# Attention layer of a four-layer graph network: layer-norm sums kept in the output's buffer, one square root for two graphs, the join in three parts, and three copies issued one unit later

**Profiler page.** How to read it: one execution, slowest core, us unless ns; L and a number is a source line. 1 busy time by engine, 2 the same in 40 slices (tenths; PEclk the granted TensorE clock), 3 DMA queues, 4 the chain that set the end, 5 groups by cost and what they waited for, 6 DMA issues and landing times. The chain is left out here.

```text
span 4871.9 us, 89987 instructions
## 1 busy us (share of the span) xinstructions
PE 3810.9 (78%) x27514; PEld 2547.0 (52%) x27514; DVE 3226.9 (66%) x13802; ACT 1267.9 (26%) x4340; POOL 1296.9 (27%) x5439
## 2 busy tenths in 40 slices
PE   6549999999999999999999998999100006778887
PEld 2248888877777666666664444444000004445554
DVE  3555555555555555567778999999999982236665
ACT  1212222222222232333332212222000000117776
POOL 0025555556566666663331000000000000000000
PEclk8769999999999999999999999999555558999999
DMA  1000000000000000000000000000000000000000
GB/s 37 25 21 2 2 2 2 2 2 2 2 2 2 2 1 2 2 2 1 1 1 1 1 0 0 1 1 1 0 0 0 0 8 0 3 2 8 9 9 12
DMA packets 29966, 20.66 MB, mean 4 GB/s; under 512 B 2673, under 2 KB 28785, under 8 KB 29553
## 3 DMA queue, kind: packets, MB, share of 16 engines
q1 hardware_dynamic: 29552, 15.80, 1.1%
HBM read 11.61 MB, written 4.19 MB: 3 GB/s over the span
## 5 line engine op out<-in xcount | busy, mean ns | idle before, releaser
L314 PE MATMUL bank<-below,ones 128*128 128x320 f32 (+2 forms) x1274 | 517.7, 488 | 0.0
L203 PEld LDWEIGHTS bank<-QX,v_col 128*128 128x128 f32 x2550 | 323.4, 189 | 311.6 <-DVE QX L504 293.3
L908 PE MATMUL bank<-junk,fm 128*128 128x512 f32 x1024 | 460.3, 592 | 0.0
L1937 PE MATMUL bank<-stats,ones 128*128 128x1 f32 x2 | 0.6, 347 | 565.4 <-DVE stats L1265 565.4
L203 PE MATMUL bank<-PW 128*128 128x128 f32 (+13 forms) x2978 | 437.3, 281 | 1.2 <-DVE PW L534 0.4
L203 PE MATMUL bank<-QX,v_col 128*128 128x128 f32 x2550 | 413.1, 292 | 20.3 <-ACT v_col L289 5.4
L203 PEld LDWEIGHTS bank<-PW 128*128 128x128 f32 x2978 | 381.6, 190 | 48.8 <-DVE PW L534 44.4
L203 PE MATMUL bank<-sc,ones 128*128 128x128 f32 x1532 | 333.1, 299 | 34.6 <-ACT arena L276 24.0
L331 PE MATMUL bank<-X,arena 128*2 128x128 f32 x7392 | 320.4, 274 | 21.1 <-DVE X L551 8.0
L478 DVE RECIPROCAL sc<-bank 128x1 f32<-128x1 f32 x383 | 64.5, 169 | 395.0 <-PE bank L203 395.0
L908 PEld LDWEIGHTS bank<-junk,fm 128*128 128x128 f32 x1024 | 194.6, 190 | 244.9 <-issue 244.9
(11 more groups left out here) (475 smaller groups left out, 8902.5 us busy)
## 6 DMA issues: line engine op xcount, KB each, us to landing
xs<-in_x SPq DMA_DIRECT2D x32, 256.0 KB, 2.9
out_dram<-arena SPq DMA_DIRECT2D x16, 256.0 KB, 2.3
adj<-in_adj SPq DMA_DIRECT2D x1, 1024.0 KB, 5.7
junk<-in_level_masks SPq DMA_DIRECT2D x1, 896.0 KB, 4.5
arena<-in_L_gnn_alpha_train SPq DMA_DIRECT2D x1, 256.0 KB, 2.6
arena<-in_L_gnn_b SPq DMA_DIRECT2D x4, 64.0 KB, 5.3
arena<-in_L_gnn_W SPq DMA_DIRECT2D x1, 192.0 KB, 2.3
w1raw<-in_L_gnn_W SPq DMA_DIRECT2D x1, 128.0 KB, 5.0
```

The costliest lines, as they stand in the source:

```text
L203: return e.matmul(o, weights, m, **kw)
L314: e.matmul(bank[7][:, 0:width], ones[:, :], below[:, 0, 0:width], start=True, stop=True)
L908: mm = e.matmul(bank[4 + k][:, :], hN[:, k, t, :], BT[:, t, :], start=False, stop=(t == T - 1))
L1937: e.matmul(bc[:, 0:1], ones[:, :], stats[:, 0:1], start=True, stop=True).then_inc(s_lm, 1)
```

**Old kernel.**

- time, median of 3 runs: 4876.49 us (4872.52 to 4882.77)
- profiled execution: 4874.1 us, its span 4871.9 us
- mean granted TensorE clock: 0.903 of full
- TensorE busy over the span: 3810.9 us (78%)
- VectorE busy: 3226.9 us (66%)
- ScalarE busy: 1267.9 us (26%)
- GpSimd busy: 1296.9 us (27%)

**Computes.**

```python
qkv = (h @ W).reshape(Bn, Nn, 3, H, HEAD_DIM).transpose(2, 0, 3, 1, 4)
q, k, v = (qkv[0], qkv[1], qkv[2])
mask = jnp.where(adj == 0, -jnp.inf, 0.0)
scores = jnp.einsum('bhid,bhjd->bhij', q, k) / np.sqrt(HEAD_DIM) + mask
attn = jax.nn.softmax(scores, axis=-1)
out = jnp.einsum('bhij,bhjd->bhid', attn, v)
...
x = _layernorm(x + _L3_gnn_ref(x, L3_gnn_W, adj), axis=-1)
# _layernorm: (x - m) / jnp.sqrt(v + 1e-5)
```

**Modification.** The residual sum is written to the output's buffer `fin` and normalised there in place. Each graph parity has its own moments (`lbs`, `lmv`, `lve`), and one `Sqrt` and one reciprocal treat both; they come in the bodies with `u == 0`, and the two normalisations (`leave`) with them. The former `join` is three functions at units 4, 5 and 6. ScalarE's copies of features, queries and keys go from units 6, 8, 10 to units 7, 9, 11.

```diff
@@ l3_scalar
+            def roots(b):
+
+                e.wait_ge(f_ve, b + 2)
+                e.activation(lve[:, :, 1, :], lve[:, :, 0, :], ACT.Sqrt).then_inc(f_sq, 2)
+
             def body(b, u, first, last):
                 for n in range(UNITS):
                     prob(b, u, n)
@@
-                    if n == 7 and not first:
-                        norm_scalar(e, f_ve, f_sq, b - 1, 0)
-                    if n == 6 and not last:
+                    if n == 10 and u == 0 and not first:
+                        roots(b - 2)
+                    if n == 7 and not last:
                         x_copy(b + 1)
-                    if n == 8 and not last:
+                    if n == 9 and not last:
                         q_copy(b + 1, 1 - u)
-                    if n == 10 and not last:
+                    if n == 11 and not last:
                         k_copy(b + 1, 1 - u)
@@
             o_copy(B - 1)
-            norm_scalar(e, f_ve, f_sq, B - 1, 0)
+            roots(B - 2)
@@ l3_vector
-            def join(b, u):
+            def divide(b, u):
                 e.wait_ge(f_p, (b + 1) * UNITS + RING)
                 e.reciprocal(rs[u], sm[u]).then_inc(f_rs, 1)
...
+            def join(b, u):
+
+                e.wait_ge(f_out[u], (b - u) * (16 // 2) + MORE)
                 e.wait_ge(f_o, b + 1 + MORE)
-                e.tensor_tensor(res[:, 1, :, :], res[:, 0, :, :], xa[:, u, :, :], ALU.add).then_inc(f_r, 1)
+                e.tensor_tensor(fin[:, u, :, :], res[:, 0, :, :], xa[:, u, :, :], ALU.add).then_inc(f_r, 1)
+
+            def moments(b, u):
+
                 e.wait_ge(f_r, b + 1 + TWO)
-                st = Steps(e, f_n, b * 3)
+                st = Steps(e, f_n, b * 3 - u)
                 for t in range(T):
-                    ins_ = e.bn_stats(lbs[:, 0, t, :], res[:, 1, t, :])
+                    ins_ = e.bn_stats(lbs[:, u, t, :], fin[:, u, t, :])
...
-                e.tensor_scalar(lve[:, 0, 0, :], lmv[:, 0, :, 1], EPS, None, ALU.add).then_inc(f_ve, 1)
+                e.tensor_scalar(lve[:, u, 0, :], lmv[:, u, :, 1], EPS, None, ALU.add).then_inc(f_ve, 1)
 
             def leave(b, u):
 
-                e.wait_ge(f_sq, b + 1)
-                e.reciprocal(lve[:, 0, 2, :], lve[:, 0, 1, :]).then_inc(f_n, 1)
-                e.wait_ge(f_n, b * 3 + 3)
-
-                e.wait_ge(f_out[u], (b - u) * (16 // 2) + MORE)
+                if u == 0:
+                    e.wait_ge(f_sq, b + 2)
+                    e.reciprocal(lve[:, :, 2, :], lve[:, :, 1, :]).then_inc(f_n, 2)
+                    e.wait_ge(f_n, b * 3 + 6)
                 for t in range(T):
-                    ins_ = e.tensor_scalar(fin[:, u, t, :], res[:, 1, t, :], lmv[:, 0, t, 0:1], lve[:, 0, 2, t:t + 1],
+                    ins_ = e.tensor_scalar(fin[:, u, t, :], fin[:, u, t, :], lmv[:, u, t, 0:1], lve[:, u, 2, t:t + 1],
                                            ALU.subtract, ALU.mult)
                 ins_.then_inc(f_done, 1)
@@
+                    if n == 4 and not first:
+                        divide(b - 1, 1 - u)
                     if n == 5 and not first:
                         join(b - 1, 1 - u)
-                    if n == 9 and not first:
-                        leave(b - 1, 1 - u)
-                    if n == 13 and not last:
+                    if n == 6 and not first:
+                        moments(b - 1, 1 - u)
+                    if n == 12 and u == 0 and not first:
+                        leave(b - 2, 0)
+                    if n == 13 and u == 0 and not first:
+                        leave(b - 1, 1)
+                    if n == 14 and not last:
                         v_copy(b + 1, 1 - u)
@@
+            divide(B - 1, 1)
             join(B - 1, 1)
+            moments(B - 1, 1)
+            leave(B - 2, 0)
             leave(B - 1, 1)
```

More of the change, by code:

```diff
@@ L1777, in join @@
                 for t in range(T):
-                    ins_ = e.bn_aggr(lmv[:, 0, t, :], lbs[:, 0, t, :])
+                    ins_ = e.bn_aggr(lmv[:, u, t, :], lbs[:, u, t, :])
                 st(ins_)
-                e.tensor_scalar(lve[:, 0, 0, :], lmv[:, 0, :, 1], EPS, None, ALU.add).then_inc(f_ve, 1)
+                e.tensor_scalar(lve[:, u, 0, :], lmv[:, u, :, 1], EPS, None, ALU.add).then_inc(f_ve, 1)
             def leave(b, u):
-                e.wait_ge(f_sq, b + 1)
-                e.reciprocal(lve[:, 0, 2, :], lve[:, 0, 1, :]).then_inc(f_n, 1)
-                e.wait_ge(f_n, b * 3 + 3)
-                e.wait_ge(f_out[u], (b - u) * (16 // 2) + MORE)
+                if u == 0:
+                    e.wait_ge(f_sq, b + 2)
+                    e.reciprocal(lve[:, :, 2, :], lve[:, :, 1, :]).then_inc(f_n, 2)
+                    e.wait_ge(f_n, b * 3 + 6)
                 for t in range(T):
-                    ins_ = e.tensor_scalar(fin[:, u, t, :], res[:, 1, t, :], lmv[:, 0, t, 0:1], lve[:, 0, 2, t:t + 1],
+                    ins_ = e.tensor_scalar(fin[:, u, t, :], fin[:, u, t, :], lmv[:, u, t, 0:1], lve[:, u, 2, t:t + 1],
                                            ALU.subtract, ALU.mult)
```

**Estimate beforehand.** TensorE was taken to set the attention layer's pace. Roots 28 us and join 15 us saved, less 15 us for copies and 1 us for the tail, gave 27 us less: 4850 us, range 4830 to 4872 us.

**Effect.** Run time stayed within half a per cent, up by 0.36%.

| | before | after |
|---|---|---|
| median | 4877.22 us (10 runs, 4872.52 to 4882.77) | 4895.76 us (10 runs, 4887.85 to 4908.13) |
| ratio to before | 1 | 1.0036, 95% interval 1.0027 to 1.0046 |
| profiled execution, span | 4874.1 us, 4871.9 us | 4890.14 us, 4887.9 us |
| ScalarE busy over the span | 1267.9 us | 1245.6 us |
| attention layer in the profile | 511.9 us | 526.2 us |

The account below looks back on a forecast made before the run.

Parts of the forecast that it names:

- A root costs 3.8 us: Attention layer: each root stops TensorE 2.05 us and low clock loses 1.7 us; seven or eight fewer give back 28 us.
- Cutting the join in three: VectorE's join: masked scores pass between its pieces, returning most of TensorE's 1.4 us wait in 15 graphs, 15 us.
- The later copies: ScalarE's features' and keys' copies: each newly stalls TensorE about half a microsecond per graph, costing 15 us.
- The strongest way to the other side: Copies stall TensorE over 1 us each, roots 4 us with longer low clock: about 4884 us; slower by over 0.2%: 0.07.
- One more normalisation at the end: Tail of the kernel: one more normalisation there costs 1 us.

**Why the prediction was wrong.**

**The main cause of the measured outcome is ScalarE's three copies, moved one unit later.** With them back at units 6, 8 and 10 and all else of the change kept, the kernel took 4852.0 us, 44 us less than the changed kernel and 27 us less than the kernel before. They act in two ways. First, TensorE now stands 0.74 us before the queries in every graph, and before the values 0.74 us in the graphs without a root and 0.31 us in those with one. The work around a stop of 0.74 us takes 2.89 us where it took 1.88 us, so it costs 1.0 us. Second, these stops lie so that its granted clock is at half for longer: 109.8 us in the layer against 79.7 us with the copies back. In the fourteen graphs in the middle of the layer the copies cost 36.3 us: 24.4 us by the stops (17.9 us of standing, and 6.5 us of work that goes with the lost overlap), 11.9 us by the clock.

**How the changed kernel comes out slower.** Half as many roots shorten the gaps of TensorE behind them by 23 us in all (37.6 to 14.5 us), and the late copies put 19 us of new gaps in (11.1 us before the queries, 7.8 us before the values). The gaps in sum, 62.3 us before and 59.5 us after, are all but equal. What remains is in the other two parts. In the fourteen graphs, which grew by 12.0 us, standing is 2.4 us less, the work, which goes up with the lost overlap, 4.2 us more, and half clock adds 10.2 us more. That last figure is of one profile each; over all runs, the clock withheld a median of 482 us of the execution in the changed kernel (one less the mean granted clock, times the span) and 473 us in the kernel before.

The steps of the prediction, one by one:

- *A root costs 3.8 us, 2.05 us of standing and 1.7 us of low clock behind it, so halving the roots gives 28 us.* The standing was counted too low: a root had a second stop of 0.46 us behind the 2.05 us (2.5 us in two waits in the profile before), and the gaps behind the roots fell by 23 us where 15 us were counted. The low clock was wrong in kind. With the copies back and half the roots, the layer still spends 79.7 us at half clock, against 85.2 us before, so some 3 us came back where 13 us were counted; the stretch of 3.4 us per graph has moved behind the gap for the masked scores, in the graphs with and without a root. The low clock did not belong to the root alone. The two errors nearly cancel: that the kernel with its copies back gained 27 us, close to the term of 28 us and to the forecast of the whole, is luck.
- *Cutting the join in three gives back most of the 1.4 us for which TensorE waits for masked scores, 15 us in all.* Wrong: the gap was 1.43 us before and is 1.47 us after. The division now stands a unit earlier, and VectorE waits there 3.25 us for TensorE's transposes of the output. With the division back at unit 5 the gap was still 1.2 to 1.3 us, since the score that TensorE waits for then came behind the moments; that kernel took 4882.65 us, 13 us less than the changed one.
- *The later copies cost half a microsecond twice per graph, 15 us.* The mechanism was right and this is the term that was mis-sized: the gaps alone are 19 us, with the overlap lost around them about 27 us (an estimate: 23 stops at 1.0 us, and six shorter ones, before the values in graphs with a root, at 0.6 us), and with the clock 44 us. The prediction took a stop for half a microsecond where it costs 1.0 us, and it counted a low clock behind the root and none for the copies.
- *The strongest way to the other side: both copies stall TensorE by more than a microsecond, the roots stop it for 4 us and hold the clock low longer, 4884 us.* The direction came true, and in part the role of the clock: 6.8 us at half clock behind four of the seven roots in the loop. The sizes of the stalls did not, 0.74 us at the copies and 1.95 us at a root. It was held for unlikely.
- *One more normalisation at the end, 1 us.* Right for the normalisations, 2.14 us instead of 1.12 us. But the last root also keeps VectorE waiting 1.68 us where it was 0.27 us, so the tail grew by 2.5 us.

**What tells the clock apart from the gaps.** With all copies late and only the root moved from unit 10 to unit 7, the gaps in sum did not fall (62.0 against 59.5 us), the time at half clock fell by 42.3 us, and the kernel took 4875.4 us, 20 us less. In the fourteen graphs the clock alone gave back 15.5 us, more than their whole gain of 12.6 us. With only the keys' copy back the gaps were 58.3 us and the kernel took 4876.5 us, 19 us less; there the clock gave 9.5 us of 13.7 us in the fourteen graphs. And the kernel before, given only the late copies, had 9.7 us more of gaps but 32.7 us less at half clock, and took 4882.0 us, ratio 1.0003. So the copies cost their stops wherever the root stands, some 24 to 27 us in the changed kernel, and the clock's part on top comes with the root for two graphs set between the queries' and the keys' copy.

The Trainium skill's page "TensorE: Matmul & The Clock Gate", section "Terms", puts the price of a gated clock at the gated time times the share of pulses that is missing, which at half clock is half the time. The traces agree where TensorE is busy: in the changed kernel its 32 matmuls with the values (L1626) took 1.08 us at full clock and 1.94 us at half. For the whole layer that rule makes 12.3 us of the 24.6 us more at half clock; counting only the 19.3 us in which TensorE was busy, it is 9.7 us.

**What stays open.** Why the clock falls behind one gap and not behind an equal one. The gap for the masked scores is 1.43 us before and 1.47 us after; the clock never fell behind it in the steady graphs before, and mostly falls behind it after. The runs show that it hangs on where the stops lie to one another, not on what rule. With the copies back and the division at unit 5 the gap is 1.2 to 1.3 us, and in that profile the clock was full for 180.9 us on end, over gaps of that size and three roots' gaps of 1.94 us; a single profile does not say how often. Also open is what the join would give with its pieces further apart.

**What to carry to other kernels.**

Halving something that stops TensorE gives back the stop itself; the low clock seen behind it may go to the next stop along, so do not count it as saved while other stops are left in the same stage. A copy that TensorE waits for has to be issued one step before TensorE comes to it: moved to the same unit, it costs a small stop each time. Here such a stop cost a third more than the gap that the profile shows, and the clock added half as much again. Before laying a difference on the clock of one profile, look at how far the clock differs between runs of the same kernel and in stretches that the edit does not touch. Before a step is moved earlier, look at what it waits for: here the division met a transpose that was not yet there, and the engine stood 3.25 us in the middle of its list.

**What the runs showed of the hardware.**

The granted clock depends on how stops are spread and not only on their sum. In one layer with the same 3904 matmuls, 72.0 us of gaps went with 52.5 us at half clock, and 59.5 us of gaps with 109.8 us (one profile each, the first with a higher clock than most runs of its kernel). Stops of 0.74 to 1.95 us, with matmuls between them, were enough to bring half clock for 3.4 or 6.8 us.

A stop costs more than its gap: with 0.74 us of gap, the transposes and queries around it took 2.89 us instead of 1.88 us.

The pattern of the clock was not steady in the changed kernel. In the kernel before each of thirteen graphs in a row took 30.5 to 30.8 us, with 3.4 us at half clock; in the changed one the graphs with a root took 31.7 to 34.9 us, with 3.4 to 10.2 us at half clock.

A square root between exponentials cost ScalarE two table loads of 1.28 us and 0.21 us of work, 2.81 us from the first load to the next exponential. The Trainium skill's page "ScalarE: Activation LUTs", section "What ACT_TABLE_LOAD costs", gives 1283 ns for a load and about 1380 ns more to drain, for every switch. The load agrees; the drain is not seen here, where each instruction starts 1.29 us after the load ahead of it.
